# Slot attention on one core: both batches of a new pair are prepared in one step, and in the middle of it

## The chip, the cores and the metric

One core of a Trainium2 chip runs the whole program. The metric is device time in microseconds, the median of several runs. Durations inside the program come from one profiled execution.

## The reference, cut to what matters

Six blocks follow each other, each added to `x` (32 batches, 64 slots, 128 features). The change touches the first, slot attention over a context of 1601 rows per batch:

```python
Pn = rmsnorm(P, input_norm_w)            # P: (32, 1601, 128); over the 128 features
k_proj = Pn @ Wk.T
v_proj = Pn @ Wv.T
for _ in range(3):
    sn = rmsnorm(slots, slot_norm_w)
    q_proj = sn @ Wq.T
    scores = einsum('bkd,bmd->bkm', q_proj, k_proj) * SCALE
    attn = softmax(scores, axis=-2)      # over the 64 slots, for each context row
    attn = attn / (sum(attn, axis=-1, keepdims=True) + EPS)
    updates = einsum('bkm,bmd->bkd', attn, v_proj)
    slots = gru_cell(updates, slots, ...)
```

The norm of a context row, `rsqrt(mean(x * x) + eps)`, is one number per row. It is computed once for a batch and used in all three iterations: it scales the row's scores, and it scales the row's weight in the sum of updates.

## The kernel before, in words

`slot_attention_stage` works on pairs of batches: 64 + 64 slots fill 128 partitions. A step `s` is one iteration of one pair. Four pairs (lanes `l = s % 4`) take turns, so that a turn of 12 steps takes four pairs through their three iterations (`round_of(s)` is 0, 1 or 2), and 48 steps take all 16 pairs. In the first four steps of a turn, new pairs enter. Each engine has its own program, written out by hand in one order for each step; the engines meet only in counting semaphores. What they do in a step `s`, in their order:

- TensorE: `score(s, 0)` and `score(s, 1)` (L549), the query of step `s + 1` (L590, L591), the turned update of step `s - 2` (L569), `sums(s - 1)` (L563), the turned query (L595), and the gates of step `s - 2` (L580).
- VectorE: `begin(s + 1)` copies the first slots of a new pair (L463); `invert` (L491, L492), `reset` (L496 to L498) and `renew` (L503 to L505) belong to the recurrent cell of steps `s - 2` and `s - 3`; then `centre(s, 0)`, `query(s + 1)` (L486) and `centre(s, 1)` take the maximum over the slots off the scores (L469, L470); `finish` adds a finished pair to `x` (L482); `total(s, 0)` and `total(s, 1)` sum the exponentials over the slots (L475, L476).
- GpSimd: `scale(s, 0)`, the power for the next query (L350), `scale(s, 1)` (L356: centred scores times the row norms), then `weigh` for both batches (L361, L363: exponentials times norm over sum).
- ScalarE: the cell's `gate` (L413, L414), `scale_update` (L405), `candidate` (L418), the squared slots (L388), `copy_update` (L409), `exp(s, 0)` (L401), `scale_q` and `copy_q` for the next query (L392, L396), `exp(s, 1)`.

The preparation of a new pair's context rows goes through three engines. ScalarE's `prepare` squares the 1664 x 128 numbers of a batch (L385) into `sq[b]`, of which there is one for each `b`. VectorE's `prepare` sums them per row and makes the mean (L458, L459). GpSimd's `norms` raises it to the power -0.5 and multiplies (L343, L345). `scale` of a step waits for the power; `sums` waits for the product. `prepared_at(s)` names what is prepared at step `s`; before, this is batch 0 of the pair that starts at `s + 2` and batch 1 of the pair that starts at `s + 1`. All three engines go through it at the end of their step: ScalarE after `exp(s, 1)`, VectorE after the two totals, GpSimd after the two weighings. So of the four new pairs of a turn, one, two, two, two and one batches are prepared at the ends of five steps in a row.

SP loads the next turn's pair into a lane: the turned context once the lane's last scores are done, the context rows (`load_rows`, read by the squares and the sums) once its last sums are done.

Of the kernel before, what the change touches and what calls it, by code (L numbers as in the profile page):

```python
# [42 lines left out]
def bc(ap, n):  # L43

    return ap.unsqueeze(2).to_broadcast([ap.shape[0], ap.shape[1], n])
# [223 lines left out]
def slot_attention_stage(nc, c, keys):  # L269

    R, L, NB = 3, 4, 2
    TURN = R * L
    STEPS = B // NB * R
    EPS = 1e-6
    with ExitStack() as ctx:
# [25 lines left out]
        def pair_of(s):  # L301

            return L * (s // TURN) + s % L

        def round_of(s):

            return s % TURN // L

        def slots_of(s):

            return slT[s % L][s // TURN % 2]

        def prepared_at(s):

            for b in range(NB):
                first = s + 2 - b
                if first < STEPS and round_of(first) == 0:
                    yield pair_of(first), first % L, b

        turn_of = {}  # L320
# [4 lines left out]
        with nc.Block() as block:  # L325
# [13 lines left out]
            @block.gpsimd  # L339
            def _(pool):  # L340
                def norms(p, l, b):
                    pool.wait_ge(meansq, turn_of[p, b])
                    nc.gpsimd.tensor_tensor(ms[l][b][:, 2, :], ms[l][b][:, 1, :], c.half[:, 0:NC_], ALU.pow).then_inc(rstd, 1)  # L343
                    pool.wait_ge(rstd, turn_of[p, b])
                    nc.gpsimd.tensor_tensor(pn[l][b][:, :, D:D + 1], ms[l][b][:, 1, :].unsqueeze(2), ms[l][b][:, 2, :].unsqueeze(2), ALU.mult).then_inc(normed, 1)  # L345

                def query(s):
                    l = s % L
                    pool.wait_ge(sl_meansq, s + 1)
                    nc.gpsimd.tensor_tensor(sc[l][:, 1:2], sc[l][:, 0:1], c.half[:, 0:1], ALU.pow).then_inc(sl_rstd, 1)  # L350

                def scale(s, b):
                    l = s % L
                    pool.wait_ge(rstd, turn_of[pair_of(s), b])
                    pool.wait_ge(centred, NB * s + b + 1)
                    nc.gpsimd.tensor_tensor(e[l][b][:, :, :], e[l][b][:, :, :], bc(ms[l][b][:, 2, :], S), ALU.mult).then_inc(scaled, 1)  # L356

                def weigh(s, b):
                    l = s % L
                    pool.wait_ge(slot_sum, NB * s + b + 1)  # L360
                    nc.gpsimd.tensor_tensor(col[l][b][:, 2, :], col[l][b][:, 1, :], ms[l][b][:, 2, :], ALU.mult).then_inc(weight, 1)  # L361
                    pool.wait_ge(weight, NB * s + b + 1)
                    nc.gpsimd.tensor_tensor(e[l][b][:, :, :], e[l][b][:, :, :], bc(col[l][b][:, 2, :], S), ALU.mult).then_inc(attn, 1)  # L363

                query(0)
                for s in (-2, -1):
                    for p, l, b in prepared_at(s):
                        norms(p, l, b)
                for s in range(STEPS):
                    scale(s, 0)  # L370
                    if s + 1 < STEPS:
                        query(s + 1)
                    scale(s, 1)
                    for b in range(NB):
                        weigh(s, b)
                    for p, l, b in prepared_at(s):
                        norms(p, l, b)

            @block.scalar
            def _(act):  # L380
# [73 lines left out]
            @block.vector  # L454
            def _(dve):
                def prepare(p, l, b, link):
                    dve.wait_ge(squared, turn_of[p, b])
                    link(nc.vector.tensor_reduce(out=ms[l][b][:, 0, :], in_=sq[b][:, :, :], op=ALU.add, axis=AX.X))  # L458
                    nc.vector.tensor_scalar(ms[l][b][:, 1, :], ms[l][b][:, 0, :], 1.0 / D, EPS, ALU.mult, ALU.add).then_inc(meansq, 1)  # L459

                def begin(s):
                    p = pair_of(s)
                    nc.vector.tensor_copy(slots_of(s)[:, :], c.XNT[:, 128 * p:128 * p + 128]).then_inc(slots_in, 1)  # L463

                def centre(s, b, link):
                    l = s % L
                    view = Sb[b][:, 0:NC_ * S].rearrange("p (c s) -> p c s", s=S)
                    dve.wait_ge(scored, NB * s + b + 1)
                    link(nc.vector.tensor_reduce(out=col[l][b][:, 0, :], in_=view, op=ALU.max, axis=AX.X))  # L469
                    nc.vector.tensor_tensor(e[l][b][:, :, :], view, bc(col[l][b][:, 0, :], S), ALU.subtract).then_inc(centred, 1)  # L470

                def total(s, b, link):
                    l = s % L
                    dve.wait_ge(exped, NB * s + b + 1)
                    link(nc.vector.tensor_reduce(out=col[l][b][:, 0, :], in_=e[l][b][:, :, :], op=ALU.add, axis=AX.X))  # L475
                    nc.vector.reciprocal(col[l][b][:, 1, :], col[l][b][:, 0, :]).then_inc(slot_sum, 1)  # L476

                def finish(t):

                    p = pair_of(t)  # L480
                    dve.wait_ge(out_turned, p + 1)
                    nc.vector.tensor_tensor(c.X[:, p, :], G[:, 0:128], c.X[:, p, :], ALU.add).then_inc(added, 1)  # L482

                def query(s):
                    dve.wait_ge(q_nat, s + 1)
                    nc.vector.tensor_scalar(sc[s % L][:, 0:1], QB[:, 128:129], 1.0 / D, EPS, ALU.mult, ALU.add).then_inc(sl_meansq, 1)  # L486

                def invert(t, link):
                    g = t % L
                    dve.wait_ge(summed, t + 1)  # L490
                    link(nc.vector.tensor_scalar(sc[g][:, 2:3], U[t % 2][:, D:D + 1], EPS, None, ALU.add))  # L491
                    nc.vector.reciprocal(sc[g][:, 3:4], sc[g][:, 2:3]).then_inc(u_inv, 1)  # L492

                def reset(t, link):
                    dve.wait_ge(rz, t + 1)
                    link(nc.vector.tensor_scalar(hn[:, 0, :], G[:, 384:512], c.bias[:, 4:5], 0.5, ALU.add, ALU.mult))  # L496
                    link(nc.vector.scalar_tensor_tensor(out=hn[:, 0, :], in0=U[t % 2][:, 128:256], scalar=1.0, in1=hn[:, 0, :], op0=ALU.add, op1=ALU.mult))
                    nc.vector.tensor_tensor(hn[:, 1, :], G[:, 256:384], hn[:, 0, :], ALU.add).then_inc(n_in, 1)  # L498

                def renew(t, link):  # L500
                    new = slots_of(t)
                    dve.wait_ge(n_out, t + 1)
                    link(nc.vector.tensor_tensor(new[:, :], new[:, :], U[t % 2][:, 384:512], ALU.subtract))  # L503
                    link(nc.vector.scalar_tensor_tensor(out=hn[:, 0, :], in0=U[t % 2][:, 256:384], scalar=1.0, in1=new[:, :], op0=ALU.add, op1=ALU.mult))
                    nc.vector.scalar_tensor_tensor(out=new[:, :], in0=hn[:, 0, :], scalar=0.5, in1=U[t % 2][:, 384:512],  # L505
                                                   op0=ALU.mult, op1=ALU.add).then_inc(slots, 1)

                link = Chain(dve, own)
                begin(0)
                query(0)  # L510
                for s in (-2, -1):
                    for p, l, b in prepared_at(s):
                        prepare(p, l, b, link)
                for s in range(STEPS + 3):
                    t, v = s - 2, s - 3
                    ahead = s + 1 < STEPS
                    if ahead and round_of(s + 1) == 0:
                        begin(s + 1)
                    if 0 <= t < STEPS:
                        invert(t, link)  # L520
                    if v >= 0:
                        reset(v, link)
                        renew(v, link)
                    if s < STEPS:
                        centre(s, 0, link)
                    if ahead:
                        query(s + 1)
                    if s < STEPS:
                        centre(s, 1, link)
                    if v >= 0 and round_of(v) == R - 1:  # L530
                        finish(v)
                    if s < STEPS:
                        total(s, 0, link)
                        total(s, 1, link)
                    for p, l, b in prepared_at(s):
                        prepare(p, l, b, link)

            @block.tensor
            def _(pe):
# [1227 lines left out]
```

## Time and profile before

| | |
|---|---|
| median of 3 runs | 2206.48 us (2197.2 to 2216.01) |
| profiled execution | 2223.66 us, its span 2221.9 us |
| TensorE / VectorE / ScalarE / GpSimd busy | 89% / 64% / 46% / 41% of the span |
| mean granted TensorE clock | 0.919 of 2.4 GHz |
| slot attention stage | about 28 to 650 us of the span, 48 steps |

The busy shares are means over stages with different limits; what a change to one stage is worth is read from that stage's own stretches. Where the profile gives the granted clock of a stretch, 1.00 is 2.4 GHz and 0.50 is 1.2 GHz; a number between them is a mean of the two levels. Times in the rows are microseconds from the span's start. A row of a timeline can merge neighbouring instructions (x52 is 52 of them); in brackets stands how long the engine idled before it and which instruction ended that.

### The profile page before, as it was taken

Reading aid. Unit: us, or ns where it says so; the run is one execution under the profiler, and the core shown is the slowest. Engines: PE = TensorE matmul, PEld = TensorE weight load, DVE = VectorE, ACT = ScalarE, POOL = GpSimd, SP = SyncE. Lnnn points to the kernel's source line nnn. Section 1 sums busy time; section 2 is a strip of 40 time slices with the busy share of each in tenths; the row PEclk is TensorE's granted clock in tenths of the full one; section 3 lists DMA queues with packets and bytes.
Section 4 is the critical chain, followed back from the end, with each engine's and each line's share of the span. In section 5 each row is a group of like instructions: output and inputs, shape, how many; then the busy total and the mean of one; then the engine's idle time right before and its main releaser. Section 6 shows DMA issues by size and latency. Waiting matters only on the chain. (4 is left out here: it accounts for less than half of the span.)

```text
span 2221.9 us, 52519 instructions
## 1 busy us (share of the span) xinstructions
PE 1979.8 (89%) x21353; PEld 1529.7 (69%) x21576; DVE 1421.0 (64%) x4250; ACT 1013.8 (46%) x1957; POOL 907.3 (41%) x604
## 2 busy tenths in 40 slices
PE   4998998999966355999999999999999999797998
PEld 4998998998954243666666666666666666595665
DVE  5778778787755236666666666666666665654444
ACT  3334334343321132666666666666666666312221
POOL 4768668677631334433433343344334421030000
PEclk7898998998975676999999999999999999768999
DMA  8025052060004137456545654564456442002000
GB/s 267 1 75 164 2 160 79 9 217 15 1 2 114 43 84 186 120 124 150 128 116 131 150 120 118 137 149 115 118 142 146 114 103 45 19 2 65 1 1 19
DMA packets 123153, 208.33 MB, mean 94 GB/s; under 512 B 12800, under 2 KB 82080, under 8 KB 122912
## 3 DMA queue, kind: packets, MB, share of 16 engines
q1 hardware_dynamic: 121888, 202.86, 35.6%
q8 instruction: 170, 2.79, 0.5%
q0 software_dynamic: 1024, 2.11, 0.3%
q14 instruction: 71, 0.58, 0.1%
HBM read 117.82 MB, written 5.26 MB: 55 GB/s over the span
## 5 line engine op out<-in xcount | busy, mean ns | idle before, releaser
L1199 DVE CUSTOM_DVE_ANT_0 ma_masked_scores<-ma_scores,ma_mask_bias 128x512 bf16<-128x512 f32 (+1 forms) x1024 | 558.5, 573 | 331.0 <-PE ma_scores L1108 327.9
L1284 ACT ACTIVATE ma_eT<-ma_scoresT 128x512 f32<-128x512 f32 (+1 forms) x832 | 481.6, 596 | 169.2 <-PE ma_scoresT L1131 147.0
L1131 PEld LDWEIGHTS ma_scoresT<-ma_q_blocks,ma_k_stack 99*128 99x128 bf16 (+1 forms) x3328 | 259.3, 99 | 177.6 <-issue 21.3
L1108 PE MATMUL ma_scores<-ma_k_stack,ma_q_blocks 96*128 96x512 bf16 (+1 forms) x1024 | 338.9, 342 | 19.2 <-DMA ma_k_stack<-ma_k_parts 11.8
L1131 PE MATMUL ma_scoresT<-ma_q_blocks,ma_k_stack 99*128 99x128 bf16 (+1 forms) x3328 | 322.7, 219 | 13.3 <-issue 0.7
L549 PE MATMUL sa_scores<-sa_qT,sk_ctxT 128*128 128x64 f32 x2496 | 295.0, 280 | 1.1 <-ACT sa_qT L396 1.1
L549 PEld LDWEIGHTS sa_scores<-sa_qT,sk_ctxT 128*128 128x128 f32 x2496 | 293.1, 198 | 1.9 <-ACT sa_qT L396 1.9
L1034 POOL CAST ma_k_parts<-ma_k_rest 128x1601 bf16<-128x1601 f32 x32 | 48.6, 1519 | 548.9 <-DVE ma_k_rest L1189 548.9
L1129 PE MATMUL ma_scoresT<-ma_eyes,ma_mask_bias 128*128 128x512 bf16 (+1 forms) x609 | 231.5, 380 | 0.0
L1142 PE MATMUL ma_sums<-ma_eT,ma_v 128*17 128x128 f32 x6656 | 219.4, 274 | 0.0
L1043 POOL TENSOR_SCALAR ma_mask_bias<-ma_mask_raw 128x1601 bf16<-128x1601 int32 x32 | 180.4, 5637 | 65.2 <-PE ma_scoresT L1131 63.0
L356 POOL TENSOR_TENSOR sa_e<-sa_e,sa_ms 128x832 f32<-128x832 f32 x96 | 151.9, 1583 | 117.7 <-DVE sa_e L470 117.7
L1142 PEld LDWEIGHTS ma_sums<-ma_eT,ma_v 128*17 128x17 f32 x6656 | 165.3, 97 | 27.6 <-issue 14.1
L563 PE MATMUL sa_u<-sk_pn,sa_e 128*64 128x129 f32 (+1 forms) x2496 | 173.1, 302 | 0.0
L563 PEld LDWEIGHTS sa_u<-sk_pn,sa_e 128*64 128x64 f32 (+1 forms) x2496 | 161.4, 154 | 9.1 <-issue 8.5
L363 POOL TENSOR_TENSOR sa_e<-sa_e,sa_col 128x832 f32<-128x832 f32 x96 | 151.9, 1582 | 7.5
L1108 PEld LDWEIGHTS ma_scores<-ma_k_stack,ma_q_blocks 96*128 96x128 bf16 x1024 | 94.9, 98 | 84.8 <-issue 53.4
L475 DVE TENSOR_REDUCE sa_col<-sa_e 128x13 f32<-128x832 f32 x96 | 98.0, 1021 | 72.3 <-ACT sa_e L401 72.0
L1576 PE MATMUL tm_bank<-c_XNT,tm_w 128*128 128x512 f32 x288 | 132.0, 602 | 0.0
L401 ACT ACTIVATE sa_e<-sa_e 128x832 f32<-128x832 f32 x96 | 86.1, 896 | 95.4 <-POOL sa_e L356 95.3
L1091 PE MATMUL ma_proj<-ma_ctxT,ma_wk 128*128 128x512 f32 (+1 forms) x250 | 113.9, 537 | 13.5 <-DVE ma_k_rest L1189 11.9
L1255 ACT ACTIVATE ma_k_parts<-ma_proj 128x512 bf16<-128x512 f32 (+1 forms) x125 | 63.1, 504 | 131.3 <-PE ma_proj L1091 113.7
(297 smaller groups left out, 3036.3 us busy)
## 6 DMA issues: line engine op xcount, KB each, us to landing
ma_k_stack<-ma_k_parts SPq DMA_DIRECT2D x384, 200.1 KB, 4.3
sk_ctxT<-in_ctxT SPq DMA_DIRECT2D x32, 800.5 KB, 7.0
ma_ctxT<-in_ctxT SPq DMA_DIRECT2D x32, 800.5 KB, 6.9
ma_mask_raw<-in_mask SPq DMA_DIRECT2D x64, 400.2 KB, 6.5
sk_pn<-in_ctx SPq DMA_DIRECT2D x32, 768.0 KB
tm_w<-in_ew SPq DMA_DIRECT2D x24, 128.0 KB
ma_q_stack<-ma_k_stack SPq DMA_DIRECT2D x12, 192.0 KB, 4.9
cm_wi<-in_wi SPq DMA_DIRECT2D x1, 2048.0 KB, 15.4
```

The source lines that it names most:

```text
L356: nc.gpsimd.tensor_tensor(e[l][b][:, :, :], e[l][b][:, :, :], bc(ms[l][b][:, 2, :], S), ALU.mult).then_inc(scaled, 1)
L363: nc.gpsimd.tensor_tensor(e[l][b][:, :, :], e[l][b][:, :, :], bc(col[l][b][:, 2, :], S), ALU.mult).then_inc(attn, 1)
L549: last = nc.tensor.matmul(Sb[b][:, S * ch:S * ch + S], pT[l][b][:, 128 * ch:128 * ch + 128], qT[s % 2][:, S * b:S * b + S], start=True, st ...
L563: last = nc.tensor.matmul(U[s % 2][S * b:S * b + S, 0:D + 1], e[l][b][0:h, ch, :], pn[l][b][0:h, ch, :], start=(ch == 0), stop=(ch == NC_ ...
L1043: nc.gpsimd.tensor_scalar(mb[k][:, :], mraw[:, :], 0, MASKED, ALU.is_equal, ALU.mult).then_inc(mask_ready, 1)
L1108: nc.tensor.matmul(S1[r % 2][:, 0:w], Q[k][0:ROWS, 4 * a + j, :], KS[k][0:ROWS, 4 * a + j, o:o + w], start=True, stop=True).then_inc(score ...
L1129: nc.tensor.matmul(out[0:h, :], mb[kb][:, 128 * ch:128 * ch + h], eyes[:, :, :].rearrange("p n q -> p (n q)"), start=True, stop=False)
L1131: last = nc.tensor.matmul(out[0:h, 128 * j:128 * j + 128], KS[kb][0:ROWS + 3, 4 * av + j, 128 * ch:128 * ch + h], Q[kb][0:ROWS + 3, 4 * av ...
L1142: last = nc.tensor.matmul(OB[32 * j:32 * j + F + 1, 128 * av:128 * av + 128], V[kb][0:h, ch, 4 * av + j, :], ET[g % NE][0:h, 128 * j:128 * ...
L1199: nc.vector.tensor_tensor_reduce(out=masked[r % 2][:, 0:w], in0=S1[r % 2][:, 0:w], in1=mb[k][:, o:o + w], scale=1.0, scalar=-3e38, op0=ALU ...
L1284: nc.scalar.activation(ET[g % NE][0:h, :], S2[g % 3][0:h, :], ACT.Exp).then_inc(exped, 1)
L1576: last = nc.tensor.matmul(bank[2 * (n % 3) + k][:, :], w[:, e, 128 * j:128 * j + 128], c.XNT[:, 512 * q:512 * q + 512], start=True, stop=True)
```

## The change

`prepared_at(s)` now names both batches of the pair that starts at `s + 2`. ScalarE's code is unchanged: it squares at the end of step `s`, so now both batches two steps ahead. VectorE and GpSimd go through `prepared_at(s - 1)` in step `s`, one step ahead of the pair's first, and no longer at the step's end: VectorE between `centre(s, 1)` and `finish`, GpSimd between `scale(s, 1)` and the weighings. Of a turn's four new pairs, two batches each are prepared in four steps. Before the loop, ScalarE squares both batches of pairs 0 and 1; VectorE and GpSimd prepare pair 0 only.

```diff
         def prepared_at(s):
 
-            for b in range(NB):
-                first = s + 2 - b
-                if first < STEPS and round_of(first) == 0:
+            first = s + 2
+            if first < STEPS and round_of(first) == 0:
+                for b in range(NB):
                     yield pair_of(first), first % L, b
...
                 query(0)
-                for s in (-2, -1):
-                    for p, l, b in prepared_at(s):
-                        norms(p, l, b)
+                for p, l, b in prepared_at(-2):
+                    norms(p, l, b)
                 for s in range(STEPS):
                     scale(s, 0)
                     if s + 1 < STEPS:
                         query(s + 1)
                     scale(s, 1)
+                    for p, l, b in prepared_at(s - 1):
+                        norms(p, l, b)
                     for b in range(NB):
                         weigh(s, b)
-                    for p, l, b in prepared_at(s):
-                        norms(p, l, b)
...
                 begin(0)
                 query(0)
-                for s in (-2, -1):
-                    for p, l, b in prepared_at(s):
-                        prepare(p, l, b, link)
+                for p, l, b in prepared_at(-2):
+                    prepare(p, l, b, link)
...
                     if s < STEPS:
                         centre(s, 1, link)
+                    for p, l, b in prepared_at(s - 1):
+                        prepare(p, l, b, link)
                     if v >= 0 and round_of(v) == R - 1:
                         finish(v)
                     if s < STEPS:
                         total(s, 0, link)
                         total(s, 1, link)
-                    for p, l, b in prepared_at(s):
-                        prepare(p, l, b, link)
```

## Rows read from the trace of the kernel before

**Rows 1.** Busy time by stretch: L356 to L356; us of each engine, clock, DMA share, GB/s.

```profile
110.07:121.07 11.00, 11.00 (x124) 10.66 (x124) 8.47 (x17) 4.18 (x10) 7.22 (x7) 1.00 0.01 2
165.05:178.49 13.44, 13.44 (x159) 12.75 (x159) 10.86 (x22) 5.82 (x12) 9.88 (x10) 1.00 0.97 319
...
193.47:209.60 16.13, 14.53 (x132) 13.89 (x130) 12.79 (x24) 6.91 (x12) 12.48 (x12) 0.82 0.41 103
```

**Rows 2.** The same view: six steps around the entry in three later turns.

```profile
165.05:248.93 83.88, 75.66 (x738) 72.25 (x737) 68.12 (x126) 36.20 (x68) 64.45 (x59) 0.90 0.38 117
314.92:397.83 82.91, 74.95 (x736) 71.30 (x734) 68.12 (x126) 36.25 (x68) 64.44 (x58) 0.90 0.38 118
464.15:547.53 83.38, 75.60 (x736) 72.19 (x734) 68.11 (x126) 36.24 (x68) 64.45 (x58) 0.90 0.38 117
```

**Rows 3.** Timeline of VectorE at an entry: start us, length us, line, operation.

```profile
184.57 1.89 DVE L458 TENSOR_REDUCE sa_ms<-sa_ctx_sq 128x13 f32<-128x1664 f32 x1 [0.19 <-ACT sa_ctx_sq L385]
...
188.57 0.22 DVE L463 COPY sa_slotsT<-c_XNT 128x128 f32<-128x128 f32 x1
...
188.97 0.33 DVE L496 TENSOR_SCALAR sa_hn<-sa_gates,c_bias 128x128 f32<-128x128 f32 x1
...
195.30 0.28 DVE L482 TENSOR_TENSOR c_X<-sa_gates,c_X 128x128 f32<-128x128 f32 x1
```

**Rows 4.** Timeline of GpSimd, the same stretch.

```profile
191.94 0.22 POOL L345 TENSOR_TENSOR sk_pn<-sa_ms 128x13 f32<-128x13 f32 x1
...
195.53 1.58 POOL L356 TENSOR_TENSOR sa_e<-sa_e,sa_ms 128x832 f32<-128x832 f32 x1
197.39 0.21 POOL L361 TENSOR_TENSOR sa_col<-sa_col,sa_ms 128x13 f32<-128x13 f32 x1 [0.27 <-DVE sa_col L476]
197.68 1.58 POOL L363 TENSOR_TENSOR sa_e<-sa_e,sa_col 128x832 f32<-128x832 f32 x1
```

**Rows 5.** Timeline of TensorE: a plain step, then the entry.

```profile
121.30 3.10 PE L563 MATMUL sa_u<-sk_pn,sa_e 128*64 128x129 f32 x52
...
125.84 5.92 PE L549 MATMUL sa_scores<-sa_qT,sk_ctxT 128*128 128x64 f32 x52
...
190.65 0.59 PE L590 MATMUL sa_query<-c_ones,sa_slots_sq 128*128 128x1 f32 x2 [1.91 <-ACT sa_slots_sq L388]
...
192.22 5.60 PE L563 MATMUL sa_u<-sk_pn,sa_e 128*64 128x129 f32 x52
```

**Rows 6.** Timeline of VectorE: last total of a plain step, first instruction of the next.

```profile
126.14 1.02 DVE L475 TENSOR_REDUCE sa_col<-sa_e 128x13 f32<-128x832 f32 x1 [1.22 <-ACT sa_e L401]
...
127.35 0.10 DVE L491 TENSOR_SCALAR sa_sc<-sa_u 128x1 f32<-128x1 f32 x1
```

**Rows 7.** Timeline of ScalarE: a plain step, then the entry.

```profile
126.04 0.34 ACT L413 ACTIVATE sa_u<-sa_gates,c_bias 128x128 f32<-128x128 f32 x1
...
182.96 3.06 ACT L385 ACTIVATE sa_ctx_sq<-sk_pn 128x1664 f32<-128x1664 f32 x2
185.93 0.32 ACT L413 ACTIVATE sa_u<-sa_gates,c_bias 128x128 f32<-128x128 f32 x1
```

**Rows 8.** Busy time by stretch of 1 us, with the DMA share before GB/s.

```profile
191.00:192.00 1.00, 1.00 (x6) 0.89 (x5) 0.97 (x3) 0.00 (x0) 0.92 (x2) 0.50 0.08 32
```

**Rows 9.** Timeline of GpSimd at the start of the stage.

```profile
38.95 2.43 POOL L343 TENSOR_TENSOR sa_ms<-sa_ms,c_minus_half 128x13 f32<-128x13 f32 x1 [1.08 <-DVE sa_ms L459]
...
44.30 1.58 POOL L356 TENSOR_TENSOR sa_e<-sa_e,sa_ms 128x832 f32<-128x832 f32 x1
```

**Rows 10.** Start of the stage: timeline of TensorE, then a stretch with its clock.

```profile
31.50 11.36 PE L549 MATMUL sa_scores<-sa_qT,sk_ctxT 128*128 128x64 f32 x52 [0.37 <-ACT sa_qT L396]
...
92.86 5.92 PE L549 MATMUL sa_scores<-sa_qT,sk_ctxT 128*128 128x64 f32 x52
...
36.00:38.00 2.00, 2.00 (x12) 2.00 (x11) 1.23 (x1) 2.00 (x2) 1.79 (x2) 0.50 1.01 410
```

**Rows 11.** The page's costliest groups: the score matmuls of all steps.

```profile
L549 PE MATMUL sa_scores<-sa_qT,sk_ctxT 128*128 128x64 f32 x2496 | 295.0, 280 | 1.1 <-ACT sa_qT L396 1.1
```

## The prediction

> **What bounds the kernel now.** I read the table of stretches first, cut where GpSimd starts the first multiplication by the row norms of a step (L356), so that each stretch is one step of the slot loop. A plain step takes 11.00 us and TensorE is busy for all of it [rows 1]. Around the entry of four new pairs the steps take 13.4 to 16.1 us, and in them no engine is full: in the step of 16.13 us VectorE works 12.79, GpSimd 12.48, TensorE 14.53, and TensorE's granted clock falls to 0.82 [rows 1]. There the step is a chain from engine to engine. Six steps around such an entry take 83.88, 82.91 and 83.38 us in the three later turns, 83.4 on average, against 6 x 11.0 = 66.0: an excess of 17.4 us per turn [rows 2]. Only these three places and the start of the stage can change; the three hold 52 us of the span of 2221.9.
>
> The chain itself is read from the timelines of the step that starts at 188.57. At the end of the step before it VectorE makes both reductions of squares (L458), 184.57 to 188.57, 4.00 us for two, and only then starts the gates of the next step [rows 3]. GpSimd, in its own order, has the powers (L343, L345) ahead of the next L356: the first mean of squares is there at 186.6, half way through VectorE's 4.00, and the second product ends at 191.94 + 0.22 = 192.16, so 5.5 us for two [rows 3, 4]. TensorE meanwhile has ended its scores and waits 1.91 us for the squared slots that stand behind VectorE's late gates; the sums that follow take 5.60 us, where the row of full speed in a plain step has 3.10 [rows 5]. So the preparation lies bare at the end of the step: VectorE's next work, and through it TensorE's, waits for it.
>
> **The change, part by part.** Nothing is added or removed in number: 32 squares on ScalarE, 32 reductions, 32 powers stay, and no DMA is moved in SP's queue. What moves is their place.
>
> *VectorE.* A step with preparation is laid out from the start of its first instruction (188.57 is 0). The second centring is over and the next instruction starts at 195.30, so at 6.73 [rows 3]. The two reductions follow, 4.00, to 10.73. The finishing addition takes 0.25. The two totals take 1.21 each when nothing holds them (126.14 to 127.35) [rows 6], to 13.4. I take 13.5. The totals' inputs are ready: the second multiplication on GpSimd ends at 195.53 + 1.58 - 188.57 = 8.54 [rows 4], and an exponential of 0.9 behind it ends near 9.65, before 11.0. Today VectorE idles there. So four such steps cost 4 x (13.5 - 11.0) = 10.0, less 0.4 for 13.4 instead of 13.5: 9.6.
>
> *GpSimd.* Its powers now stand ahead of the two weighings, and who waits for the weighings is TensorE's sums. The first mean of squares is ready at 8.8, the powers run to 14.3, the weighings, 1.87 each (197.39 to 197.68 + 1.58), to 18.0 [rows 4], which is 4.5 into the next step. The next L356 starts 4.9 after the step's start (193.47) [rows 1], so GpSimd is not late for it, by 0.4 us. TensorE's sums can start at 4.5; they started at 192.22 - 188.57 = 3.65 in the chain of today [rows 5]. From there: sums 3.1 at full clock, the turned query, 1.35 us of gates, scores 5.92 [rows 5], to about 15.2, 1.7 into the step after. VectorE's second centring wants the scores at 4.74 of that step: 3.0 us of slack. With sums of 5.6 the scores end at 17.7 and 0.5 is left. So the delay of the sums costs nothing as long as the scores run at full clock. If that cover went, each microsecond would go onto the step.
>
> *ScalarE.* The squares stay at the end of a step, one step ahead of their reductions, two in each of four steps instead of 1, 2, 2, 2, 1. Behind them in ScalarE's order stand the two gate functions (L413, L414), for which VectorE's reset waits. At the first entry step VectorE has no preparation to cover them any more. In a plain step L413 starts at 126.04; with two squares of 3.06 us together ahead of it [rows 7] the gate functions end near 129.7. VectorE's reset would start 0.4 after the step's start (188.57 to 188.97) [rows 3], so at 127.75; it waits 1.9. Today a square and a reduction cost 2.4 there (the step of 13.44) [rows 1], so little is gained at this step. At the three later boundaries squares that start at 9.65 end at 12.7, the gate functions at 13.3, and the reset is wanted at 13.5 + 0.4 = 13.9: nothing, if the exponential before them is not late. It is late when TensorE's sums run at the low clock, because the query's copy stands before it: sums to 10.1, the turned query and its copy 0.6, exponential to 11.6, squares to 14.7, gate functions to 15.2, an excess of 1.3, or 1.7 with a slow turn. TensorE still has 13.5 less 11.2 (the plain step and the turned output) = 2.3 us to idle in each such step: from its scores' end at 1.7 to the squared slots at 2.1 (190.65 less 188.57) [rows 3, 5], and after 1.0 of small matmuls from 3.1 to the weighings' end at 4.5. Behind the gap of 1.91 us the sums ran slowly today [rows 5], so I expect a fall about every second step: after a low step the scores end late and the gap before the next sums is gone. I take one such delay per turn, 1.3; the bounds are 0 and 3 x 1.7.
>
> *Loads.* ScalarE needs both halves of a pair's rows at the end of the step two before its first, where it needed the second half a step later. The third new pair's rows are the tightest: the DMA engines are nearly idle from 191 on (a share of 0.08) [rows 8], and ScalarE would ask for them at about 196, where its exponential of that step ends. Nothing, with 5 us and more in hand.
>
> *First turn.* VectorE reduces two instead of three before the loop. GpSimd's first L356 starts at 44.30 today [rows 9]; one power and product less is 2.7, and the 1.08 it waited for the second mean [rows 9] goes too, since both halves of the first pair are now squared one after the other: 40.5. But only a part of this 3.8 is passed on. The scores of step 0 run to 31.50 + 11.36 = 42.86 [rows 10], and behind them come 0.8 of query matmuls and VectorE's 0.2, so the power of the next query starts at 44.0, where it started at 45.84, right behind L356 (44.30 + 1.58): 1.9. From there TensorE's scores of step 1 are 1.9 earlier. In the two steps after it the reductions, 4.00, fill VectorE's wait for ScalarE as above; followed with the same durations to the scores of step 4, which started at 92.86 [rows 10], I come to 89.4, a gain of 3.4 us. Bounds: 5 if the clock rises earlier, minus 2 (3.4 less 5.4) if one set of scores more is caught at the low level.
>
> **Sum.** A later turn has an excess of 9.6 + 1.9 + 1.3 = 12.8 against 17.4, a gain of 4.6; three give 13.8; with 3.4 it is 17.2 us. The profiled execution took 2223.66 (span 2221.9 and 1.8 around it), so it would take 2206.5. The median of the runs is 17 us below the profiled one, with no sign in the trace of where; I take the same 17.2 off it: 2206.5 - 17.2 = 2189.3.
>
> **Rivals.**
> *All of it is covered.* No clock fall reaches the path: 17.4 - 11.5 = 5.9 per turn, 17.7, and 3.4 to 6 at the start: 21 to 24 us, 2183 to 2185. For it: VectorE's 13.4 is a sum of rows without a wait. Against it: the slow sums of today's chain, which follow a gap of the same size [rows 5].
> *The squares take the place of the reductions.* Clock falls at every boundary, so the gate functions come 1.7 late at three boundaries per turn: an excess of 11.5 + 5.0 = 16.5, a gain of 0.9 per turn, 2.7 + 3.4 = 6 us in all, 2200. For it: ScalarE took L413 only when its squares were done, at 185.93 [rows 7]. Against it: a late step leaves TensorE no gap to fall in.
> *The low clock catches the scores.* This is the case that ends slower. The place is TensorE between the sums, now begun 0.9 us later in the step, and the scores behind them. At the start of the stage the 52 score matmuls took 11.36 us where a plain step has 5.92 [rows 5, 10], at a granted clock of 0.50, the level of 1.2 GHz, and TensorE was busy for 2.00 of 2.00 us in the middle of them [rows 10]: unbroken score work did not bring the clock back. One such event costs 5.4 less the slack of 0.5 to 3.0, so 2.4 to 4.9, 3.7 in the middle. It decides from two events per turn (7.4 against 4.6). Three per turn give 11.1 - 4.6 = 6.5 each, 19.5 in all, less 3.4: 16 us slower, 2222. Against it: all score matmuls of the trace sum to 295.0 us [rows 11]; less two sets of 11.36 that is 5.92 for each of the other 46 steps, so after the start no scores ran at the low level.
>
> The Trainium skill differs here from the row. Its page TensorE: Matmul & The Clock Gate, Part 1, says that "the default state is throttled, and activity releases the throttle". By that the low level ends within the scores by their own work: with half of the 5.4, less the slack, an event costs about 1.0 as an estimate, three per turn leave a gain of 1.6 per turn, and this case gives 2198. The rows of the start disagree with it; the measurement decides, so this version has a chance of 0.02 and the one above 0.06.
>
> **How the numbers follow.** Forecast 2189.3, chance 0.58, its own range 2181 to 2199. All covered 0.20, squares in the way 0.14, clock on the scores 0.06 (and 0.02 for its milder version). The runs shown lie up to 9.5 us from their median. The range goes from 2183 less 7 to 2200 plus 7: 2176 to 2207. A change of 1%, 22 us, is about what a measurement here can tell from none. Faster by more than that needs half of the second case and the upper fifth of the first, 0.22; slower by more is the upper half of the last, 0.03; the rest is 0.75.
>
> **What would show it.** In the new profile the steps with preparation should take 13.5 us, some 15, and six steps around an entry 77 to 80 instead of 83.4. VectorE's reductions should start within 0.1 us of the second centring's end, without a wait for ScalarE, and its totals without a wait too. The reset of the first entry step should wait about 1.9 us for L414. L356 should start at 40.5 in the first step. I am wrong if the weighings come later than 4.5 us into the next step, if VectorE waits for scores there, or if score matmuls of 11 us turn up.

## The result, and the profile after

The changed kernel is slower: 2237.95 us, the median of 13 runs (2218.36 to 2253.13), beside 2212.96 us for the kernel before in as many (2197.2 to 2216.32). The ratio is 1.0127, with a 95% interval of 1.0097 to 1.0158. The profiled execution took 2251.76 us, near the upper end of its runs; the ratio leaves such disturbed runs out.

The table of stretches of the changed kernel, cut like [rows 1] from one L356 to the next (columns as there; the last row is a stretch of 2 us inside a set of scores):

```profile
150.69:161.68 10.99, 10.99 (x124) 10.65 (x123) 8.47 (x17) 4.18 (x10) 7.22 (x8) 1.00 0.64 168
161.68:174.70 13.02, 13.02 (x156) 12.51 (x156) 8.84 (x20) 7.21 (x13) 7.21 (x7) 1.00 0.97 312
...
189.27:206.26 16.99, 13.98 (x115) 13.47 (x115) 12.58 (x23) 7.20 (x12) 12.43 (x11) 0.77 0.37 98
206.26:225.50 19.24, 18.62 (x154) 17.78 (x155) 12.73 (x25) 6.99 (x13) 12.47 (x12) 0.76 0.01 2
202.00:204.00 2.00, 2.00 (x12) 2.00 (x11) 0.00 (x0) 0.00 (x0) 1.67 (x2) 0.50 0.00 0
```

A plain step is what it was, 10.99 us. The first entry step takes 13.02 instead of 13.44. But a later one, which I expected at 13.5, takes 16.99 and 19.24 us, more than the 16.13 of before. VectorE works 12.58 and 12.73 us in them, as foreseen; the granted clock is 0.77 and 0.76. In the last row TensorE is busy for all of 2 us at a granted clock of 0.50, the level of 1.2 GHz. The same view over six steps around the entry, beside [rows 2]:

```profile
161.68:258.20 96.52, 85.01 (x736) 81.85 (x734) 67.31 (x126) 36.17 (x68) 64.19 (x58) 0.81 0.33 101
324.51:421.78 97.27, 85.44 (x736) 82.35 (x734) 67.45 (x126) 36.09 (x68) 64.20 (x58) 0.79 0.32 100
488.09:585.49 97.40, 85.70 (x736) 82.61 (x734) 67.46 (x126) 36.09 (x68) 64.18 (x59) 0.79 0.32 100
```

96.5, 97.3 and 97.4 us stand against 83.9, 82.9 and 83.4 before. The loss is in these three places, 41 us together in this execution. The first L356 came 3.2 us earlier than before, and the stages behind slot attention, which the change does not touch, took 10 us less than in the profiled execution of before; so the two profiled executions differ by 28 us, and the medians by 25. Where the loss starts is seen on two timelines. VectorE, in the step that prepares the second new pair:

```profile
192.51 1.88 DVE L457 TENSOR_REDUCE sa_ms<-sa_ctx_sq 128x13 f32<-128x1664 f32 x1
...
194.51 1.88 DVE L457 TENSOR_REDUCE sa_ms<-sa_ctx_sq 128x13 f32<-128x1664 f32 x1
...
196.50 0.28 DVE L481 TENSOR_TENSOR c_X<-sa_gates,c_X 128x128 f32<-128x128 f32 x1
```

The two reductions run 192.51 to 196.4 without a wait, as planned, and `finish` (now L481, in [rows 3] L482) comes behind them, done at 196.78. TensorE in the same stretch, from the gates of the step before to those of the step after:

```profile
180.95 0.46 PE L578 MATMUL sa_gates<-sa_uT,c_wcT 128*128 128x128 f32 x2 [3.10 <-DVE c_X L481]
...
183.34 6.57 PE L547 MATMUL sa_scores<-sa_qT,sk_ctxT 128*128 128x64 f32 x52
...
193.59 0.33 PE L593 MATMUL sa_query<-c_ident,sa_qn 128*128 128x128 f32 x1
196.93 0.46 PE L578 MATMUL sa_gates<-sa_uT,c_wcT 128*128 128x128 f32 x2 [3.01 <-DVE c_X L481]
...
198.35 11.19 PE L547 MATMUL sa_scores<-sa_qT,sk_ctxT 128*128 128x64 f32 x52
...
210.85 5.29 PE L561 MATMUL sa_u<-sk_pn,sa_e 128*64 128x129 f32 x52
...
217.03 0.46 PE L578 MATMUL sa_gates<-sa_uT,c_wcT 128*128 128x128 f32 x2 [0.62 <-DVE c_X L481]
...
218.44 5.92 PE L547 MATMUL sa_scores<-sa_qT,sk_ctxT 128*128 128x64 f32 x52
```

The turned query (L593) is over at 193.92. The gates (L578) could start then; they start at 196.93, after 3.01 us in which TensorE does nothing, and the row names the releaser: VectorE's L481. Then the scores take 11.19 us, where [rows 5] has 5.92, and the sums behind them 5.29. `gate(t)` waits for `added`: the gates of a pair are written into the bank `G`, in which the finished slots of the pair before it stand turned until `finish` has read them. Nine of the twelve entry steps have such a gap, of 3.01 to 3.15 us. Behind six of them a whole score set takes 11.2 us; behind the other three the slow stretch is short, and the set takes 6.14 to 6.57 us (the first one above). In the three entry steps right behind a whole slow set the gap is only 0.62 to 1.28 us, and the scores take 5.92 (the last one above). Over the whole stage, from the groups of TensorE's instructions (columns as on the page):

```profile
L547 PE MATMUL sa_scores<-sa_qT,sk_ctxT 128*128 128x64 f32 x2496 | 327.9, 299 | 1.1 <-ACT sa_qT L395 1.1
...
L578 PE MATMUL sa_gates<-sa_uT,c_wcT 128*128 128x128 f32 x288 | 61.6, 298 | 31.1 <-DVE c_X L481 31.1
```

TensorE idles 31.1 us ahead of the gates, all of it for `finish`; the sum of the score matmuls is 327.9 us, 32.9 more than in [rows 11].

### The profile page after: what moved, and what is told of

Same layout as the page of the kernel before. It is cut to its first block and busy times, and to the rows that moved or that the text cites. A ratio compares the mean times of both kernels' runs of the same rounds, so it can differ in the third digit from the quotient of the medians.

```text
span 2250.0 us, 52742 instructions
## 1 busy us (share of the span) xinstructions
PE 2013.4 (89%) x21576; PEld 1553.1 (69%) x21576; DVE 1417.9 (63%) x4250; ACT 1013.7 (45%) x1957; POOL 906.2 (40%) x604
## 5 line engine op out<-in xcount | busy, mean ns | idle before, releaser
L547 PE MATMUL sa_scores<-sa_qT,sk_ctxT 128*128 128x64 f32 x2496 | 327.9, 299 | 1.1 <-ACT sa_qT L395 1.1
L547 PEld LDWEIGHTS sa_scores<-sa_qT,sk_ctxT 128*128 128x128 f32 x2496 | 326.5, 216 | 1.9 <-ACT sa_qT L395 1.9
L1127 PE MATMUL ma_scoresT<-ma_eyes,ma_mask_bias 128*128 128x512 bf16 (+1 forms) x832 | 316.5, 380 | 0.2 <-ACT ma_q_blocks L1268 0.2
L356 POOL TENSOR_TENSOR sa_e<-sa_e,sa_ms 128x832 f32<-128x832 f32 x96 | 151.9, 1583 | 149.7 <-DVE sa_e L469 149.3
L561 PE MATMUL sa_u<-sk_pn,sa_e 128*64 128x129 f32 (+1 forms) x2496 | 165.0, 293 | 1.8 <-POOL sa_e L363 1.6
L561 PEld LDWEIGHTS sa_u<-sk_pn,sa_e 128*64 128x64 f32 (+1 forms) x2496 | 153.3, 148 | 11.0 <-issue 8.8
L1093 PE MATMUL ma_proj<-ma_wv,ma_ctxT 128*128 128x128 f32 (+1 forms) x832 | 119.7, 282 | 3.2 <-ACT ma_v L1261 3.2
```

The lines of the kernel that those rows point to most:

```text
L547: last = nc.tensor.matmul(Sb[b][:, S * ch:S * ch + S], pT[l][b][:, 128 * ch:128 * ch + 128], qT[s % 2][:, S * b:S * b + S], start=True, st ...
L561: last = nc.tensor.matmul(U[s % 2][S * b:S * b + S, 0:D + 1], e[l][b][0:h, ch, :], pn[l][b][0:h, ch, :], start=(ch == 0), stop=(ch == NC_ ...
L1127: nc.tensor.matmul(out[0:h, :], mb[kb][:, 128 * ch:128 * ch + h], eyes[:, :, :].rearrange("p n q -> p (n q)"), start=True, stop=False)
```

## The experiments

My theory after reading these rows, W: `finish` behind 4 us of reductions holds TensorE ahead of its gates, and the gap brings the low clock, at which the scores run. Rival P: GpSimd's powers ahead of the weighings make the sums late. Rival S: bunching two batches and their squares into one step is what costs. The first four experiments were measured beside runs of the kernel before with a median of 2209.71 us, the other three on another chip beside runs with a median of 2213.62; each ratio is to the runs beside it.

**finish_first.** The changed kernel with `finish` ahead of the reductions again:

```diff
+                    if v >= 0 and round_of(v) == R - 1:
+                        finish(v)
                     for p, l, b in prepared_at(s - 1):
                         prepare(p, l, b, link)
-                    if v >= 0 and round_of(v) == R - 1:
-                        finish(v)
```

> The changed kernel with one swap on VectorE: finish, which adds a finished pair to x, stands ahead of the two preparations again. Theory W (finish reads the bank that the gate matmuls of the next pair write, and behind 4 us of reductions it holds TensorE ahead of its gates; the gap brings the low clock, which the scores then run at): six steps around an entry come down to 77 to 80 us, no score set of 11 us after the start, and the time is 14 to 20 us below the kernel before. Rival P (the powers ahead of the weighings make the sums late): the wait ahead of the sums stays, and the time stays 15 us or more above the kernel before.

Measured: 2191.18 us, ratio to before 0.9912 (0.988 to 0.9944). One swap turns a loss of 25 us into a gain of 18.5. VectorE's timeline, with the second centring, `finish` and the first reduction:

```profile
188.55 1.02 DVE L469 TENSOR_TENSOR sa_e<-sa_scores,sa_col 128x832 f32<-128x832 f32 x1
189.49 0.28 DVE L481 TENSOR_TENSOR c_X<-sa_gates,c_X 128x128 f32<-128x128 f32 x1
189.69 1.88 DVE L457 TENSOR_REDUCE sa_ms<-sa_ctx_sq 128x13 f32<-128x1664 f32 x1
```

TensorE's timeline beside it:

```profile
190.79 0.33 PE L593 MATMUL sa_query<-c_ident,sa_qn 128*128 128x128 f32 x1
...
192.30 5.92 PE L547 MATMUL sa_scores<-sa_qT,sk_ctxT 128*128 128x64 f32 x52
...
200.96 3.10 PE L561 MATMUL sa_u<-sk_pn,sa_e 128*64 128x129 f32 x52 [1.85 <-POOL sa_e L363]
...
214.18 5.86 PE L561 MATMUL sa_u<-sk_pn,sa_e 128*64 128x129 f32 x52 [1.85 <-POOL sa_e L363]
```

Between the turned query's end (191.12) and the scores (192.30) stand only the gates; the scores take 5.92. The sums still wait for the weighings, 1.85 us, which is what P named. The table of stretches, six steps around each entry, then the first and a later entry step:

```profile
161.43:238.75 77.32, 70.21 (x738) 67.27 (x737) 66.67 (x126) 36.45 (x68) 63.87 (x58) 0.96 0.41 126
304.72:382.07 77.35, 70.25 (x738) 67.29 (x737) 66.66 (x126) 36.46 (x68) 63.82 (x58) 0.96 0.41 126
448.04:524.42 76.38, 68.41 (x736) 65.55 (x734) 66.54 (x126) 36.42 (x68) 63.79 (x59) 0.98 0.41 127
161.43:174.45 13.02, 13.02 (x156) 12.51 (x156) 8.85 (x20) 7.21 (x13) 7.21 (x7) 1.00 0.98 317
187.66:200.87 13.21, 11.36 (x123) 10.84 (x123) 12.39 (x24) 7.03 (x12) 12.35 (x13) 1.00 0.49 128
```

Six steps take 77.3, 77.4 and 76.4 us, a later entry step 13.21. Groups of TensorE's instructions, beside the 327.9 and 31.1 of above:

```profile
L547 PE MATMUL sa_scores<-sa_qT,sk_ctxT 128*128 128x64 f32 x2496 | 295.0, 280 | 1.1 <-ACT sa_qT L395 1.1
...
L578 PE MATMUL sa_gates<-sa_uT,c_wcT 128*128 128x128 f32 x288 | 56.0, 276 | 0.5 <-DVE c_X L481 0.5
```

W holds on its numbers, but for the third turn's 76.4, which lies just under its 77 to 80. GpSimd's powers still stand ahead of the weighings, and P's wait ahead of the sums is there; the loss is gone all the same, and with it P as its cause.

**weigh_first.** The changed kernel with the powers behind the weighings:

```diff
-                    for p, l, b in prepared_at(s - 1):
-                        norms(p, l, b)
                     for b in range(NB):
                         weigh(s, b)
+                    for p, l, b in prepared_at(s - 1):
+                        norms(p, l, b)
```

> The changed kernel, but GpSimd makes the powers behind the two weighings and not ahead of them. Theory W: the gate matmuls still wait for the finishing addition, and the powers now hold the next step's first multiplication by up to 3 us: the time is that of the changed kernel or up to 35 us more (2235 to 2275). Rival P: with the weighings early again the sums come early, and the time falls to the kernel before or below it.

Measured: 2249.22 us, ratio 1.014 (1.0087 to 1.0194), so no nearer to the kernel before than the changed kernel. The gates still wait for `finish`:

```profile
L578 PE MATMUL sa_gates<-sa_uT,c_wcT 128*128 128x128 f32 x288 | 62.4, 302 | 24.2 <-DVE c_X L481 24.2
```

By itself this run does not rule out P: the moved powers have a cost of their own (finish_weigh_first, below), which could hide a gain. What rules it out is finish_first.

**end_of_step.** The first half of the change alone: the new `prepared_at`, the loops of before.

```diff
         def prepared_at(s):
-            for b in range(NB):
-                first = s + 2 - b
-                if first < STEPS and round_of(first) == 0:
+            first = s + 2
+            if first < STEPS and round_of(first) == 0:
+                for b in range(NB):
                     yield pair_of(first), first % L, b
```

> The first half of the change alone: both batches of a new pair in one step, but on all engines at the end of the step, as in the kernel before. Theory W: finish stands ahead of the preparation, so nothing of the loss appears; four steps of two preparations instead of 1, 2, 2, 2, 1 cost about the same: within 8 us of the kernel before. Rival S (two batches in one step, and their squares bunched on ScalarE, are what costs): 10 to 25 us slower than the kernel before.

Measured: 2213.04 us, ratio 1.0023 (0.9996 to 1.0049). Six steps around the first entry, in the table of stretches:

```profile
163.73:247.80 84.07, 77.03 (x738) 73.70 (x737) 68.10 (x126) 36.26 (x68) 64.42 (x59) 0.88 0.37 116
```

84.07 us beside 83.88 [rows 2]: two batches in one step cost what 1, 2, 2, 2, 1 cost at the end of the step. In the middle of it finish_first has the same bunching, and gains. S falls.

**before_finish_last.** The kernel before, with `finish` moved behind the totals and the preparation and nothing else changed:

```diff
-                    if v >= 0 and round_of(v) == R - 1:
-                        finish(v)
                     if s < STEPS:
                         total(s, 0, link)
                         total(s, 1, link)
                     for p, l, b in prepared_at(s):
                         prepare(p, l, b, link)
+                    if v >= 0 and round_of(v) == R - 1:
+                        finish(v)
```

> The kernel before with one instruction moved: VectorE's finishing addition of 0.28 us stands at the end of the step, behind totals and preparation. Theory W: the gates of the next pair, which could start 9 to 10 us into the step, wait until its end near 15, the scores behind them come 5 us late, and with the low clock on some of them the twelve entry steps lose 4 to 8 us each: 2260 to 2310. If the place of finish doesn't matter: within 5 us of the kernel before.

Measured: 2339.3 us, ratio 1.0586 (1.0552 to 1.062), beyond my range. TensorE's timeline at the first of these steps:

```profile
180.33 0.33 PE L595 MATMUL sa_query<-c_ident,sa_qn 128*128 128x128 f32 x1 [1.54 <-ACT sa_qn L392]
188.03 0.77 PE L580 MATMUL sa_gates<-sa_uT,c_wcT 128*128 128x128 f32 x2 [7.37 <-DVE c_X L482]
...
190.72 11.20 PE L549 MATMUL sa_scores<-sa_qT,sk_ctxT 128*128 128x64 f32 x52
```

The gates wait 7.37 us, the scores behind them take 11.20: an instruction of 0.28 us, moved down its engine's order in twelve steps, costs some 130 us.

**fill_gap.** To part the wait from the clock, the changed kernel got work in the gap and nothing else but the wait for the second centring ahead of it, which is over before the reductions begin. The added matmuls write a part of the score bank that nothing reads; their result is not used.

```diff
                         flip_query(s + 1)
+                    if 0 < t and s < STEPS and round_of(t - 1) == R - 1:
+                        pe.wait_ge(centred, NB * s + NB)
+                        for _ in range(12):
+                            nc.tensor.matmul(Sb[1][:, 512:640], c.mq[:, :], c.ident[:, :], start=True, stop=True)
                     if 0 <= t < STEPS:
                         gate(t)
```

> The changed kernel with work put into TensorE's gap: 12 fp32 matmuls of 128 x 128 x 128 per entry step, about 2.7 us, behind the turned query and ahead of the gates, into a part of the score bank that nothing reads; their result is not used. If the loss has two parts, the wait for finish and the low clock behind it: no score set of 11 us is left, entry steps are 14.5 us, and the time is about 2207, 16 above the kernel with finish first (the wait alone) and 30 below the changed kernel (the clock's part). If the clock is no part of it: the time stays near 2238 or rises by the added work.

Measured: 2202.19 us, ratio 0.9947 (0.9919 to 0.9976): 36 us below the changed kernel with 37 us of matmuls more in it, and even faster than the kernel before. TensorE's timeline in the gap (L616 is the added work; the 12 matmuls stand there as x24), then the gates:

```profile
191.48 2.84 PE L616 MATMUL sa_scores<-c_ident,c_mq 128*128 128x128 f32 x24
194.65 0.46 PE L578 MATMUL sa_gates<-sa_uT,c_wcT 128*128 128x128 f32 x2 [0.33 <-DVE c_X L481]
```

The gates still start only when `finish` is done, at 194.65; 0.33 us of idle time is left of 3.0. The stretches of six steps, and the groups of the scores and of the added work:

```profile
161.02:242.05 81.03, 78.14 (x834) 75.38 (x833) 66.86 (x126) 37.00 (x68) 64.06 (x59) 1.00 0.39 120
308.02:388.99 80.97, 78.12 (x834) 75.36 (x833) 66.79 (x126) 36.99 (x68) 64.06 (x58) 1.00 0.39 121
```

```profile
L547 PE MATMUL sa_scores<-sa_qT,sk_ctxT 128*128 128x64 f32 x2496 | 295.0, 280 | 1.1 <-ACT sa_qT L395 1.1
...
L616 PE MATMUL sa_scores<-c_ident,c_mq 128*128 128x128 f32 x312 | 37.1, 275 | 0.0
```

The granted clock is 1.00 in these stretches, no score set after the first two of the stage is slow, and six steps take 81.0 us. So in the traces the wait alone costs 81.0 less 77.0 (the mean of finish_first) = 4 us per turn, 12 in all; the low clock that follows the empty gap costs 97.1 (the mean of the changed kernel) less 81.0 = 16 per turn, 48 in the profiled execution of the changed kernel, which was one of its longest. Over all runs the ratios give less: the changed kernel lies 1.8% above fill_gap, some 40 us, and fill_gap 0.35% above finish_first, some 8 us, with intervals that overlap. So the size of the wait's part rests on the traces.

**finish_weigh_first.** finish_first with the powers behind the weighings, to see what the place of the powers does once the large wait is gone (the edits are the two shown above, together).

> Finish first, but GpSimd's powers behind the weighings. In the kernel with finish first TensorE waits 19.6 us in all for the weighings, hidden behind VectorE's 13.2 us. If it is hidden, taking it away gains nothing, and the powers now hold the next step's first multiplication by about 3 us in each of twelve steps: 15 to 40 us above finish first. If the wait for the weighings does cost: below finish first by up to 15 us.

Measured: 2222.58 us, ratio 1.0044 (1.0022 to 1.0065), 31 us above finish_first (29 by the two ratios). GpSimd's timeline, from the first weighing of an entry step to the next step's first multiplication:

```profile
185.14 0.21 POOL L361 TENSOR_TENSOR sa_col<-sa_col,sa_ms 128x13 f32<-128x13 f32 x1 [3.75 <-DVE sa_col L475]
...
187.27 1.58 POOL L363 TENSOR_TENSOR sa_e<-sa_e,sa_col 128x832 f32<-128x832 f32 x1
188.80 2.45 POOL L343 TENSOR_TENSOR sa_ms<-sa_ms,c_minus_half 128x13 f32<-128x13 f32 x1
...
194.01 0.21 POOL L345 TENSOR_TENSOR sk_pn<-sa_ms 128x13 f32<-128x13 f32 x1
194.18 1.58 POOL L356 TENSOR_TENSOR sa_e<-sa_e,sa_ms 128x832 f32<-128x832 f32 x1
```

GpSimd idles 3.75 us ahead of the first weighing, because the totals it needs stand behind VectorE's reductions; then the powers run 188.80 to 194.2 and L356 comes right behind them, where in finish_first it follows the weighing at once. Of the two places tried, the one ahead of the weighings is the better: there the powers fill GpSimd's wait.

**squares_mid.** What the rows still showed open in finish_first: the first entry step, 13.02, where VectorE's reset waits for the gate functions behind two squares. ScalarE's squares go to the middle of the step in which they are reduced.

```diff
-                for s in (-2, -1):
-                    for p, l, b in prepared_at(s):
-                        prepare(p, l, b)
+                for p, l, b in prepared_at(-2):
+                    prepare(p, l, b)
...
+                    for p, l, b in prepared_at(s - 1):
+                        prepare(p, l, b)
                     if 0 <= t < STEPS:
                         copy_update(t)
...
                         exp(s, 1)
-                    for p, l, b in prepared_at(s):
-                        prepare(p, l, b)
```

> Finish first, and ScalarE's squares moved as well: from the end of the step before to the middle of the same step, behind the squared slots and ahead of the copy of the turned update, where ScalarE waits for GpSimd. If the step of 13.02 us at an entry is the squares ahead of the gate functions: it becomes 11.0, the four entry steps stay at 13.2, and the time is 6 us below finish first. If the squares then hold the exponential or the copy of the update: entry steps of 14 us or more and no gain.

Measured: 2179.73 us, ratio 0.9861 (0.9824 to 0.9897): the fastest of all, some 11 us below finish_first where I expected 6 (11 by the two ratios too). ScalarE's timeline at the first entry:

```profile
165.65 0.34 ACT L412 ACTIVATE sa_u<-sa_gates,c_bias 128x128 f32<-128x128 f32 x1
...
168.82 3.05 ACT L384 ACTIVATE sa_ctx_sq<-sk_pn 128x1664 f32<-128x1664 f32 x2
```

L412 runs as soon as the gates are there, and the squares start at 168.82 behind the squared slots. The stretches of six steps in two turns, then the first entry step:

```profile
160.69:236.38 75.69, 70.07 (x738) 67.18 (x737) 66.67 (x126) 36.27 (x68) 63.89 (x59) 0.95 0.41 129
302.35:377.17 74.82, 70.02 (x736) 67.34 (x734) 66.52 (x126) 36.22 (x68) 63.84 (x58) 0.95 0.42 130
...
160.69:171.79 11.10, 11.10 (x125) 10.76 (x124) 8.60 (x18) 6.99 (x12) 7.20 (x7) 1.00 0.94 300
```

That step is 11.10 us; the one behind it takes 13.56 where finish_first has 13.21. The third turn, with two slow sets of sums, took 78.4. From the first L356 of the first step to that of the last, the profiled execution is 2.7 us shorter than finish_first's (559.1 against 561.9); the rest behind that instruction, nearly all of it stages that the edit does not touch, is 10 us shorter: in the nine profiled executions this rest took 1573 to 1597 us without any visible relation to the edits. So the step is explained, but most of the 11 us is not.

## Why the prediction was wrong, point by point

**The step that failed** is in the part on GpSimd, where TensorE's chain is written as "sums 3.1 at full clock, the turned query, 1.35 us of gates, scores 5.92". Between the turned query and the gates stands a wait for `finish`, and the change moves `finish` behind 4.00 us of reductions. I costed "the finishing addition takes 0.25" as an item of VectorE's own sum and did not ask who waits for it; the wait stood in the sum at nothing. By the prediction's own layout `finish` ends at 11.0 after the step's start and the turned query is over near 8: the 3 us could be read off that layout before anything ran. It measured 3.01 to 3.15 us in nine of the twelve entry steps, with the low clock behind it. The code has the wait (`gate` waits for `added`), and the trace of before shows it only once, at the last gates of the stage, since `finish` was otherwise early:

```profile
643.67 0.46 PE L580 MATMUL sa_gates<-sa_uT,c_wcT 128*128 128x128 f32 x2 [0.48 <-DVE c_X L482]
```

**The consequence was a rival, in another place.** "The low clock catches the scores" had 0.06 and its own sum of 2222. Its mechanism is what happened in six sets: unbroken score work stayed at 1.2 GHz, as at the start of the stage [rows 10]. I looked for the gap ahead of the sums; it was ahead of the gates, with the scores next. A set at the low level takes 11.19, 5.3 more, and the profiled execution has six such sets besides the two at the start, and three slightly slow ones, in which the level rose again soon after the scores began.

**The rest of the sum was right but for one term**, as finish_first shows. VectorE's entry step: 13.4 forecast, 13.21 measured. The reset of the first entry step: forecast to wait 1.9 for L413 (L414 of before); VectorE's timeline of the changed kernel has 1.81:

```profile
170.19 0.35 DVE L495 TENSOR_SCALAR sa_hn<-sa_gates,c_bias 128x128 f32<-128x128 f32 x1 [1.81 <-ACT sa_u L413]
```

The weighings' end: 4.5 into the next step, 4.6 to 4.9 measured; later than 4.5 was one of the prediction's own signs of being wrong, but the steps of finish_first keep their 13.2 us all the same. The first L356: 40.5, measured 41.06 in the changed kernel, whose first power came 0.56 later than before; the scores of step 4 came at 89.49, forecast 89.4. The loads: no square waited for a row. The term that failed is the delay of 1.3 per turn by a late copy of the query, which did not come: one set of sums per turn was slow, but it was the one of the fourth entry step, behind which ScalarE has no squares. So the "all of it is covered" case describes finish_first, with a gain of 6.4 per turn. The whole forecast, a ratio of 2189.3 / 2206.48 = 0.992, is near the measured ratio of finish_first, 0.9912, and not that of the change; that it is so near is in part chance, since its gain per turn, 4.6, was too small.

**The Trainium skill's sentence** in TensorE: Matmul & The Clock Gate, Part 1, that activity releases the throttle, did not hold for six of the nine score sets behind a gap of 3 us: the granted clock was 0.50 for 2.00 busy us of 2.00 within a set of 11.19, and came back within the sums behind it. It agrees with the three sets of 6.14 to 6.57 us.

**Open.** The runs of the changed kernel spread over 35 us, and the time goes with the mean granted clock: 0.934 and 0.935 in the two shortest (2218.36 and 2220.83 us), 0.910 to 0.918 in the six of 2249 us and more. How many score sets were slow in the runs without a profile is not known, nor why three of the nine gaps were followed by a short slow stretch only. Giving the turned output a bank of its own, so that no gate waits for `finish`, was not tried: all eight banks are in use.

## What to carry to other kernels

When work is put into the middle of an engine's order, list every instruction behind it that signals someone, and lay its new end against the earliest moment at which its waiter could run: an addition of 0.28 us that frees a bank weighed more than the 4 us put ahead of it. A wait on TensorE has two prices, the wait and the clock behind it; filling the gap with matmuls whose result is thrown away tells them apart (4 and 16 us per turn in the traces here). Put short instructions that free something first, long ones that nobody needs soon behind them.

## What the runs showed of the hardware that was not expected

TensorE fully busy with the score matmuls stayed at a granted clock of 0.50, 1.2 GHz, for whole sets of 11.2 us, and returned to 2.4 GHz within the sums that followed; in three sets it returned soon after the scores began. What decides between the two, these runs do not tell. Adding 37.1 us of matmuls to idle gaps made a kernel 36 us faster. Gaps of the same size differ in what follows: in each of finish_first's three later turns the first two gaps of 1.85 us ahead of the sums were followed by sums of 3.10, and the third by 5.86, 5.86 and 4.38.
